# Attention scores: one Exp over four PSUM banks replaced by two Exps over two banks each

## The chip, the cores and the metric

The kernel runs on the 8 NeuronCores of one Trainium2 chip. Every core runs the same program on its own sequence of the batch; no data passes between cores. The metric is the device time of the slowest core, in microseconds (us).

## The reference

Input: x of 8 sequences x 4096 tokens x 1024 features, one sequence for each core. Two "sandwich" layers follow, and each sublayer is x = x + layernorm(sublayer(layernorm(x))): full softmax attention with rotary embedding, a low-rank gelu FFN, a circular-convolution ("bind/unbind") attention, and a coupled FFN. Only the first sublayer is touched here:

```python
q = q.reshape(b, s, H, HD).transpose(0, 2, 1, 3)      # H = 16, HD = 64, s = 4096
...
scores = jnp.einsum('bhqd,bhkd->bhqk', q, k) / jnp.sqrt(HD)
probs = jax.nn.softmax(scores, axis=-1)
ctx = jnp.einsum('bhqk,bhkd->bhqd', probs, v)
```

## The kernel before

Each engine has its own instruction list, filled in program order by `p.emit(engine, ...)`, and each list runs in that order. Waits between engines are semaphore waits written by hand (`p.emit`, L115, issues them ahead of the instruction). `p.fence(engine, sem)` (L126, L127) appends a DRAIN and then a NOP that increments a semaphore, so whoever waits for it starts after everything ahead of it on that engine is done.

`build_l0_attn` is the first sublayer. After the layernorm (xn^T goes to the DRAM tensor xnq) and the V stage (V for all heads goes to `vw`, 65 columns for each head, the 65th being ones, which gives the softmax denominator), it loops over 8 pairs of heads. For a pair it projects q and k (`qt`, `kt_`: two heads of 64 rows stacked on 128 partitions, 4096 tokens) and applies the rotary embedding. Then for each of 8 blocks `qb` of 512 queries it runs 16 steps `kc2`, each over 256 keys, as two chunks `kc` of 128 keys for two heads:

1. TensorE: four score matmuls (L1816), key chunk x head, 64 rows deep, 512 queries wide, into the four PSUM banks of `ps_sc` (128x2048). The two heads lie on different row halves of the array (`tile_position`). Then a fence.
2. ScalarE: one Exp (L1820) from `ps_sc` 128x2048 to the bf16 tile `pt` 128x2048.
3. TensorE: four P*V matmuls (L1839), each 128 rows deep, 65 columns of weights, 512 queries, accumulated over all 32 key chunks in `ps_cxA` (first head) and `ps_cxB` (second head). The first of them waits for the Exp.

The score matmuls of the next step stand behind the P*V matmuls of this step in TensorE's list. After the 16 steps a tail copies the two accumulators to `cstage` (L1844), transposes them in four pieces (L1854), divides by the denominators (L1862 to L1868) and stores `ctout`. In all there are 8 x 8 x 16 = 1024 steps. The four PSUM banks of `ps_sc`, two of `ps_cx` and two transpose banks fill the eight banks.

Of the kernel before, what the change touches and what calls it, by code (L numbers as in the profile page):

```python
# [8 lines left out]
F32 = mybir.dt.float32  # L9
BF16 = mybir.dt.bfloat16  # L10
AF = mybir.ActivationFunctionType
# [7 lines left out]
TB = 512  # L19
# [1500 lines left out]
def build_l0_attn(p, com, x_ap, y_ap, w, xnq_dram, ctx_dram, pref="t0"):  # L1520
# [5 lines left out]
    s_dv = p.sem(pref + "_dv")  # L1526
    s_ac = p.sem(pref + "_ac")
    s_mm = p.sem(pref + "_mm")
# [4 lines left out]
    def dvc(fn, wait=(), inc=s_dv):  # L1533
        p.emit("vector", fn, wait=list(wait) + [(s_dv, p.cnt(s_dv))], inc=inc)

    tring = TRing(p, pref)
    ps_sc = p.ps(pref + "_sc", [128, 2048], F32)
    ps_cxA = p.ps(pref + "_cxA", [128, 512], F32)
    ps_cxB = p.ps(pref + "_cxB", [128, 512], F32)

# [2 lines left out]
                                                 F32, side="right"))  # L1543
# [21 lines left out]
    HW_ = 65  # L1565

    with p.scope():
# [4 lines left out]
        for g in range(8):  # L1572
            gb = g % 2
            for t in range(TPB):
                gi = g * TPB + t
                wl = []
                if g >= 2:
# [3 lines left out]
                       wait=wl, inc=s_ld[gb], inck=16)  # L1581
            ldv = p.cnt(s_ld[gb])
            for t in range(TPB):
# [4 lines left out]
                       wait=[(s_ld[gb], ldv)], inc=s_dv)  # L1588
                p.emit("scalar", lambda E, x=xt, c=L.stats_q[:, gi:gi + 1]:
                       E.activation(sqdum[:], x, AF.Square, accum_out=c),  # L1590
                       wait=[(s_ld[gb], ldv), (s_ac, p.cnt(s_ac))], inc=s_ac)
# [6 lines left out]
            for t in range(TPB):  # L1598
# [4 lines left out]
                    wait=[(s_dv, finv)])  # L1603
            apply_done = p.fence("vector", s_dv)
            for c in range(8):
# [3 lines left out]
                if c == 0 and g >= 2:  # L1609
# [9 lines left out]
                   wait=[(s_dv, grp_apply[g])], inc=s_xw[gb], inck=16)  # L1619
# [5 lines left out]
    with p.scope():  # L1625
        blk = [p.sb(pref + f"_blk{i}", [128, 8 * TB], BF16) for i in range(2)]
        vw = p.sb(pref + "_vw", [128, 32 * 16 * HW_], BF16)
# [3 lines left out]
                                                    F32, side="right"))  # L1631
# [3 lines left out]
        for k in range(8):  # L1635
            bpar = k % 2
            wait = [(s_wcv, base_cv + k - 1)] if k >= 2 else [(s_wcv, base_cv)]
            p.emit("sync", lambda E, d=stg[:, bpar * D:(bpar + 1) * D],
                   sr=w["wv"][k * 128:(k + 1) * 128, :]: E.dma_start(d, sr),
                   wait=wait, inc=s_wl2[bpar], inck=16)  # L1640
            p.emit("vector", lambda E, d=wvb[:, k * D:(k + 1) * D],
                   sr=stg[:, bpar * D:(bpar + 1) * D]: E.tensor_copy(d, sr),
                   wait=[(s_wl2[bpar], p.cnt(s_wl2[bpar]))], inc=s_wcv)
# [5 lines left out]
        for tb in range(8):  # L1649
            gb = tb % 2  # L1650
            wl = [(s_mm, vt_mm[0])] if tb >= 2 else []
# [4 lines left out]
                   wait=wl, inc=s_xq[gb], inck=16)  # L1656
            ldq = p.cnt(s_xq[gb])
            for dc_ in range(8):
                psm = ps_sc[:, (dc_ % 2) * 512:(dc_ % 2) * 512 + 512]
                for c in range(8):  # L1660
                    wl = []
                    if c == 0:
                        wl = [(s_xq[gb], ldq), (s_ac, vtc_ac[0])]
                    p.emit("tensor", lambda E, o=psm,
                           l=wvb[:, c * D + dc_ * 128:c * D + (dc_ + 1) * 128],
                           r=blk[gb][:, c * TB:(c + 1) * TB],
                           st=(c == 0), sp=(c == 7):
                           E.matmul(o, l, r, start=st, stop=sp),  # L1668
                           wait=wl, inc=s_mm)
# [4 lines left out]
                       wait=[(s_mm, gv), (s_ac, p.cnt(s_ac))], inc=s_ac)  # L1674
                vtc_ac[0] = p.fence("scalar", s_ac)
                for t4 in range(4):
                    i, bank, freev = tring.next()
# [4 lines left out]
                           wait=[(s_ac, vtc_ac[0]), (s_dv, freev)], inc=s_mm)  # L1682
# [5 lines left out]
                                                 h=16, e=HW_)  # L1688
# [3 lines left out]
                           wait=[(s_mm, gv2), (s_dv, p.cnt(s_dv))], inc=s_dv)  # L1692
# [12 lines left out]
        for j, (key, dst) in enumerate((("rope_c", ropeC), ("rope_s", ropeS))):  # L1705
            wl = [] if j == 0 else [(s_wcv, p.cnt(s_wcv))]
# [4 lines left out]
                   inc=s_wcv)  # L1711
# [6 lines left out]
        qt = p.sb(pref + "_qt", [128, S], BF16)  # L1718
        kt_ = p.sb(pref + "_kt", [128, S], BF16)
        swb = p.sb(pref + "_swb", [128, S], BF16)  # L1720
        pt = p.sb(pref + "_pt", [128, 2048], BF16)
# [11 lines left out]
        for pair in range(8):  # L1733
# [62 lines left out]
                dvc(lambda E, dst=dst: E.tensor_add(dst[:], dst[:], swb[:]))  # L1796
            rope_dv[0] = p.fence("vector", s_dv)

            for qb in range(8):
                for kc2 in range(16):  # L1800
                    for sub in range(2):
                        kc = kc2 * 2 + sub
                        for hh, base in enumerate((0, 64)):
                            wl = []
                            if hh == 0 and sub == 0:
                                wl = [(s_ac, last_exp[0]),
                                      (s_dv, rope_dv[0])]
                            p.emit("tensor", lambda E,
                                   o=ps_sc[:, hh * 1024 + sub * 512:
                                           hh * 1024 + (sub + 1) * 512],  # L1810
                                   l=kt_[base:base + 64,
                                         kc * 128:(kc + 1) * 128],
                                   r=qt[base:base + 64,
                                        qb * TB:(qb + 1) * TB],
                                   tp=(base, 0):
                                   E.matmul(o, l, r, start=True, stop=True,  # L1816
                                            tile_position=tp),
                                   wait=wl, inc=s_mm)
                    gv = p.fence("tensor", s_mm)
                    p.emit("scalar", lambda E: E.activation(  # L1820
                        pt[:], ps_sc[:, 0:2048], AF.Exp, scale=0.125),
                           wait=[(s_mm, gv), (s_ac, p.cnt(s_ac))], inc=s_ac)
                    last_exp[0] = p.cnt(s_ac)
                    for sub in range(2):
                        kc = kc2 * 2 + sub
                        for hh, ps_cx in enumerate((ps_cxA, ps_cxB)):
                            h = pair * 2 + hh
                            wl = []
                            if hh == 0 and sub == 0:
                                wl = [(s_ac, last_exp[0])]  # L1830
                                if kc2 == 0:
                                    wl.append((s_dv, last_ctev[0]))
                            p.emit("tensor", lambda E, o=ps_cx[0:65, 0:TB],
                                   l=vw[:, kc * 1040 + h * HW_:
                                        kc * 1040 + (h + 1) * HW_],
                                   r=pt[:, hh * 1024 + sub * 512:
                                        hh * 1024 + (sub + 1) * 512],
                                   st=(kc == 0), sp=(kc == 31):
                                   E.matmul(o, l, r, start=st, stop=sp),  # L1839
                                   wait=wl, inc=s_mm)  # L1840
                pv_gv = p.fence("tensor", s_mm)
                for hh, ps_cx in enumerate((ps_cxA, ps_cxB)):
                    p.emit("vector", lambda E, hh=hh, ps_cx=ps_cx:
                           E.tensor_copy(cstage[0:65, hh * 512:hh * 512 + 512],  # L1844
                                         ps_cx[0:65, 0:TB]),
                           wait=[(s_mm, pv_gv), (s_dv, p.cnt(s_dv)),
                                 (s_cx, last_ctx_st[0])], inc=s_dv)
                cs_dv = p.fence("vector", s_dv)
                last_ctev[0] = cs_dv
                for t4 in range(TPB):  # L1850
                    i, bank, freev = tring.next()
                    for hh in range(2):
                        p.emit("tensor", lambda E, hh=hh, t4=t4, bank=bank:
                               E.transpose(bank[:, hh * 65:hh * 65 + 65],  # L1854
                                           cstage[0:65,
                                                  hh * 512 + t4 * 128:
                                                  hh * 512 + (t4 + 1) * 128],
                                           com.ident_f[0:65, 0:65]),
                               wait=[(s_dv, max(cs_dv, freev))] if hh == 0
                               else [], inc=s_mm)  # L1860
                    gv2 = p.fence("tensor", s_mm)
                    dvc(lambda E, bank=bank: E.reciprocal(  # L1862
                        rcl[:, 0:1], bank[:, 64:65]), wait=[(s_mm, gv2)])
                    dvc(lambda E, bank=bank: E.reciprocal(
                        rcl[:, 1:2], bank[:, 129:130]))
                    for hh in range(2):
                        dvc(lambda E, hh=hh, t4=t4, bank=bank:
                            E.tensor_scalar_mul(  # L1868
                                ctout[:, t4 * 128 + hh * 64:
                                      t4 * 128 + (hh + 1) * 64],  # L1870
                                bank[:, hh * 65:hh * 65 + 64],
                                rcl[:, hh:hh + 1]))
                    tring.free[i] = p.cnt(s_dv)
                ct_fence = p.fence("vector", s_dv)
                dst = ctx_dram[qb * TB:(qb + 1) * TB,
                               pair * 128:(pair + 1) * 128]
                p.emit("sync", lambda E, d=dst: E.dma_start(
                    d.rearrange("(t q) c -> q t c", q=128),
                    ctout.ap().rearrange("q (t c) -> q t c", c=128)),
                       wait=[(s_dv, ct_fence)], inc=s_cx, inck=16)  # L1880
                last_ctx_st[0] = p.cnt(s_cx)
# [8 lines left out]
    for g in range(8):  # L1890
        gb = g % 2
        for t in range(TPB):
            gi = g * TPB + t
            wl = []
# [264 lines left out]
```

How the kernel before makes its waits and increments, by code:

```python
        def f(E, pairs=pairs, fn=fn, hinc=hinc, inck=inck):  # L113
            for h, v in pairs:
                E.wait_ge(h, v)
            ins = fn(E)
            if hinc is not None:
                ins.then_inc(hinc, inck)
# [15 lines left out]
            def f(E, h=h, t=tgt, e=e):  # L134
                if e in ("vector", "scalar", "gpsimd"):
                    E.drain()
                E.nop().then_inc(h, 1)
                E.wait_ge(h, t)
```

## Time and profile before

| | |
|---|---|
| median of 3 runs | 13271.11 us (13252.63 to 13283.07) |
| the profiled execution | 13270.14 us |
| its span on the slowest core (core 1) | 13268.6 us |
| spans of the eight cores | 13185.8 to 13268.6 us |
| busy on core 1: PE, PEld, DVE, ACT | 44%, 14%, 24%, 24% of the span |
| mean granted TensorE clock, core 1 | 0.618 (0.50 is 1.2 GHz, 1.00 is 2.4 GHz) |

PE is TensorE's matmuls and PEld its weight loads; DVE is VectorE, ACT is ScalarE. A trailing q (PEq, PEldq, ACTq) is the engine's sequencer: drains, nops and semaphore waits. The end of a matmul is modelled, so from one matmul to the next the differences of start times are what is read. Idle time stands with the instruction that ended it, and `<-` names what released it.

### The profile page before, as it was taken

The numbers are of one execution on the slowest core, as the hardware profiler recorded it, in microseconds if no ns is written. First come the engines' busy times: TensorE is split into PE (matmuls) and PEld (weight loads), VectorE is DVE, ScalarE is ACT, GpSimd is POOL, SyncE is SP. The second block draws the span as 40 slices with busy tenths as digits, with TensorE's granted clock in tenths as the row PEclk, the third lists the DMA queues.
The fourth block names the chain that finished last, engine by engine and source line by source line (L and its number), as shares of the span: only waits on it lengthen the run. The fifth ranks groups of instructions, "written<-read, shape, count | busy, mean of one in ns | idle before, by whom it ended". The sixth has DMA issues, their size and how long they took to land.

```text
span 13268.6 us, 74860 instructions; the slowest of 8 cores (13185.8 to 13268.6 us)
## 1 busy us (share of the span) xinstructions
PE 5867.2 (44%) x19160; PEld 1889.7 (14%) x19160; DVE 3123.6 (24%) x4975; ACT 3185.8 (24%) x2665; POOL 28.6 (0%) x10
## 2 busy tenths in 40 slices
PE   2554545455454544545455056543322331444454
PEld 1111111111111111111111021111111110111121
DVE  4111010100101001010100332324454444133333
ACT  1003323233232323323233122201222222022221
POOL 0000000000000000000000000000000000000000
PEclk9665565655555555555555556676666665577776
DMA  2010010100101010010100401020000002100000
GB/s 80 26 51 3 4 30 3 31 4 4 30 4 31 3 32 3 4 30 3 31 4 3 174 36 39 32 70 24 15 13 13 22 10 84 65 13 26 13 26 13
DMA packets 209997, 364.63 MB, mean 27 GB/s; under 512 B 13123, under 2 KB 150469, under 8 KB 209103
## 3 DMA queue, kind: packets, MB, share of 16 engines
q1 hardware_dynamic: 209616, 359.83, 8.0%
q8 instruction: 204, 3.34, 0.1%
q14 instruction: 177, 1.45, 0.0%
HBM read 267.51 MB, written 92.27 MB: 27 GB/s over the span
## 4 chain that ended last, share of the span: by engine, by line
issue 35%; ACT 19%; DVE 14%; PEld 10%; PEldq 10%; DMA 7%; DVEq 1%; SPq 1%; PE 1%; ACTq 1%; POOLq 0%
ACT t_pt L1820 15%; PEldq L126 8%; PEldq L115 2%; DMA t_blk<-xnq 2%; DMA g_xg<-sc 1%; PEld t_cxB L1839 1%; PEld t_sc L1816 1%; DVE g_outT L983 1%; PEld t_cxA L1839 1%; DVE g_twscr L978 1%; DVE t_ctout L1868 1%; PEld g_pb L913 1%; PEld g_pa L913 1%; DVE t_cstage L1844 1%; DVEq L126 1%
## 5 line engine op out<-in xcount | busy, mean ns | idle before, releaser
L1820 ACT ACTIVATE t_pt<-t_sc 128x2048 bf16<-128x2048 f32 x1024 | 1922.9, 1878 | 4341.1 <-PEq L127 4341.0
L1839 PE MATMUL t_cxA<-t_pt,t_vw 128*65 128x512 bf16 x2048 | 1196.7, 584 | 2391.6 <-ACT t_pt L1820 2391.6
L1844 DVE COPY t_cstage<-t_cxA 65x512 f32<-65x512 f32 x64 | 44.0, 687 | 5078.2 <-PEq L127 5078.2
L1839 PE MATMUL t_cxB<-t_pt,t_vw 128*65 128x512 bf16 x2048 | 1219.1, 595 | 0.0
L1816 PE MATMUL t_sc<-t_qt,t_kt 64*128 64x512 bf16 x4096 | 1017.1, 594 | 234.9 <-DVEq L127 210.6
L1839 PEld LDWEIGHTS t_cxA<-t_pt,t_vw 128*65 128x65 bf16 x2048 | 304.1, 148 | 3478.5 <-issue 3462.2
L1240 PE MATMUL a_pa<-a_xnT,a_Aq 128*128 128x512 bf16 x256 | 74.1, 442 | 693.9 <-DVEq L127 683.0
L1839 PEld LDWEIGHTS t_cxB<-t_pt,t_vw 128*65 128x65 bf16 x2048 | 326.0, 159 | 231.0 <-issue 214.9
L913 PE MATMUL g_pa<-g_outB,g_w 128*128 128x512 bf16 x768 | 222.9, 442 | 295.7 <-DVEq L127 271.9
L463 PE MATMUL f_ph<-f_ptb,f_v 128*128 128x512 bf16 x512 | 248.0, 585 | 101.8 <-issue 76.7
L1778 PE MATMUL t_ptr<-t_blk,t_wqp 128*128 128x512 bf16 x512 | 137.5, 417 | 321.5 <-DMA t_blk<-xnq 309.6
L1668 PE MATMUL t_sc<-t_blk,t_wvb 128*128 128x512 bf16 x512 | 222.1, 613 | 117.5 <-DMA t_blk<-xnq 92.4
L1816 PEld LDWEIGHTS t_sc<-t_qt,t_kt 64*128 64x128 bf16 x4096 | 135.2, 105 | 968.2 <-issue 968.2
L1416 PE MATMUL a_pa<-a_xnT,a_dinv 128*128 128x512 bf16 x256 | 73.1, 437 | 404.1 <-DVEq L127 393.2
L1854 PE MATMUL t_ptr<-c_ident_f,t_cstage 65*128 65x65 f32 x512 | 115.6, 328 | 276.7 <-DVEq L127 140.5
L942 DVE TENSOR_SCALAR g_trow<-g_trow,g_scr 1x512 f32<-1x512 f32 x24 | 11.4, 474 | 864.7 <-ACTq L127 864.7
L468 ACT ACTIVATE f_htb<-f_ph,f_b1c 128x512 bf16<-128x512 f32 x256 | 176.3, 689 | 153.8 <-PEq L127 152.0
L913 PE MATMUL g_pb<-g_outB,g_w 128*128 128x512 bf16 x768 | 195.6, 401 | 31.4 <-issue 31.4
L1686 DVE CAST t_vw<-t_ptr 128x128 bf16<-128x128 f32 x256 | 75.3, 294 | 479.1 <-PEq L127 479.0
L918 ACT ACT_TABLE_LOAD x24 | 30.8, 1283 | 629.6 <-PEq L127 629.6
L1672 ACT ACTIVATE t_vtc<-t_sc,t_bvc 128x512 f32<-128x512 f32 x64 | 44.1, 689 | 573.8 <-PEq L127 573.8
L206 PE MATMUL f_ptr<-c_ones,f_brow 1*128 1x1 f32 x80 | 17.3, 347 | 358.6 <-POOLq L137 358.6
(343 smaller groups left out, 7128.2 us busy)
## 6 DMA issues: line engine op xcount, KB each, us to landing
t_blk<-xnq SPq DMA_DIRECT2D x72, 1024.0 KB, 5.3
g_xg<-sc SPq DMA_DIRECT2D x96, 512.0 KB, 3.3
t_xga<-x SPq DMA_DIRECT2D x32, 512.0 KB, 8.6
ctxd<-t_ctout SPq DMA_DIRECT2D x64, 256.0 KB, 2.3
t_xgb<-x SPq DMA_DIRECT2D x32, 512.0 KB, 7.4
t_cg<-ctxd SPq DMA_DIRECT2D x32, 512.0 KB, 8.0
sc<-t_xo SPq DMA_DIRECT2D x32, 512.0 KB, 4.3
f_xg<-sc SPq DMA_DIRECT2D x32, 512.0 KB, 6.4
```

The lines of the kernel that those rows point to most:

```text
L115: E.wait_ge(h, v)
L126: self.emit(eng, lambda E: E.drain())
L463: E.matmul(o, l, r, start=st, stop=sp),
L468: E.activation(d, s, AF.Gelu_apprx_tanh, bias=bc),
L913: E.matmul(o, l, r, start=st, stop=sp),
L978: sg=sg: E.scalar_tensor_tensor(tw_scr[:], i0, sg, p_cp[:, 0:TB], ALU.mult, ALU.mult),
L1668: E.matmul(o, l, r, start=st, stop=sp),
L1778: E.matmul(o, l, r, start=st, stop=sp),
L1816: E.matmul(o, l, r, start=True, stop=True, tile_position=tp),
L1820: p.emit("scalar", lambda E: E.activation(pt[:], ps_sc[:, 0:2048], AF.Exp, scale=0.125), wait=[(s_mm, gv), (s_ac, p.cnt(s_ac))], inc=s_ac)
L1839: E.matmul(o, l, r, start=st, stop=sp),
L1844: E.tensor_copy(cstage[0:65, hh * 512:hh * 512 + 512], ps_cx[0:65, 0:TB]),
```

## The change

`ps_sc` (128x2048) becomes two tiles `ps_sc2[0]` and `ps_sc2[1]` of 128x1024, two PSUM banks each. A step now covers one chunk of 128 keys instead of two: two score matmuls (one for each head) into the tile of slot `sl = kc % 2`, a fence, an Exp over 128x1024 into the half `sl` of `pt`, and two P*V matmuls. There are 32 such steps for each query block instead of 16. The wait ahead of the score matmuls is for the Exp that used the same slot two steps before (`exp_slot[sl]`), not for the last Exp. The order of emission stays: scores of a chunk, fence, Exp of the chunk, P*V of the chunk, then the scores of the next chunk. All matmuls keep their shapes, their number and their accumulation order for each bank. The V stage uses `ps_sc = ps_sc2[0]`, whose 1024 columns it already kept to.

```diff
-    ps_sc = p.ps(pref + "_sc", [128, 2048], F32)
+    ps_sc2 = [p.ps(pref + f"_sc{i}", [128, 1024], F32) for i in range(2)]
+    ps_sc = ps_sc2[0]
...
+            exp_slot = [0, 0]
             for qb in range(8):
-                for kc2 in range(16):
-                    for sub in range(2):
-                        kc = kc2 * 2 + sub
-                        for hh, base in enumerate((0, 64)):
-                            wl = []
-                            if hh == 0 and sub == 0:
-                                wl = [(s_ac, last_exp[0]),
-                                      (s_dv, rope_dv[0])]
...
+                for kc in range(32):
+                    sl = kc % 2
+                    psl = ps_sc2[sl]
+                    for hh, base in enumerate((0, 64)):
+                        wl = []
+                        if hh == 0:
+                            wl = [(s_ac, exp_slot[sl]), (s_dv, rope_dv[0])]
...
                     gv = p.fence("tensor", s_mm)
-                    p.emit("scalar", lambda E: E.activation(
-                        pt[:], ps_sc[:, 0:2048], AF.Exp, scale=0.125),
+                    p.emit("scalar", lambda E, sl=sl, psl=psl: E.activation(
+                        pt[:, sl * 1024:(sl + 1) * 1024], psl[:, 0:1024],
+                        AF.Exp, scale=0.125),
                            wait=[(s_mm, gv), (s_ac, p.cnt(s_ac))], inc=s_ac)
-                    last_exp[0] = p.cnt(s_ac)
-                    for sub in range(2):
-                        kc = kc2 * 2 + sub
-                        for hh, ps_cx in enumerate((ps_cxA, ps_cxB)):
...
+                    exp_slot[sl] = p.cnt(s_ac)
+                    last_exp[0] = exp_slot[sl]
+                    for hh, ps_cx in enumerate((ps_cxA, ps_cxB)):
+                        h = pair * 2 + hh
+                        wl = []
+                        if hh == 0:
+                            wl = [(s_ac, exp_slot[sl])]
...
```

## Rows read from the trace of the kernel before

**Rows 1.** Longest waits over the whole span: us in total, times, longest.
```profile
ACT t_pt L1820 <- PEq L127: 4341.0, 1023, 112.8
...
PE t_cxA L1839 <- ACT t_pt L1820: 2391.6, 1024, 3.6
...
PEld t_sc L1816 <- issue: 968.2, 1024, 27.1
```

**Rows 2.** Busy time by stretch: eight head pairs, first Exp to last; clock follows POOL.
```profile
1026.60:1711.10 684.50, 355.04 (x1072) 90.64 (x1072) 34.92 (x126) 238.55 (x128) 0.00 (x0) 0.54 0.01 3
...
6598.20:7288.80 690.60, 360.43 (x1072) 92.05 (x1072) 34.92 (x126) 238.61 (x128) 0.00 (x0) 0.53 0.01 3
sum 5472.90, PE 2833.97 PEld 727.74 DVE 279.35 ACT 1908.51 POOL 0.00; mean PE 354.25 PEld 90.97 DVE 34.92 ACT 238.56 POOL 0.00
```

**Rows 3.** Timeline of one step at 1.2 GHz: start, us, instruction, idle time before.
```profile
3010.24 1.03 PE L1816 MATMUL t_sc<-t_qt,t_kt 64*128 64x512 bf16 x4
3011.58 1.88 ACT L1820 ACTIVATE t_pt<-t_sc 128x2048 bf16<-128x2048 f32 x1 [3.30 <-PEq L127]
...
3013.60 0.61 PE L1839 MATMUL t_cxA<-t_pt,t_vw 128*65 128x512 bf16 x1 [2.33 <-ACT t_pt L1820]
...
3014.00 0.63 PE L1839 MATMUL t_cxB<-t_pt,t_vw 128*65 128x512 bf16 x1
...
3014.43 0.63 PE L1839 MATMUL t_cxA<-t_pt,t_vw 128*65 128x512 bf16 x1
...
3014.85 0.63 PE L1839 MATMUL t_cxB<-t_pt,t_vw 128*65 128x512 bf16 x1
...
3015.42 1.03 PE L1816 MATMUL t_sc<-t_qt,t_kt 64*128 64x512 bf16 x4
```

**Rows 4.** Chain that ended last, in that step: start, us, what.
```profile
3011.41 0.03 PEldq L127
...
3011.58 1.89 ACT t_pt L1820
```

**Rows 5.** ScalarE's groups by shape, whole span: count, busy us, mean ns, idle before.
```profile
L1260 ACT ACTIVATE a_n<-a_n 128x2048 f32<-128x2048 f32 x24 | 45.8, 1910 | 2.2
...
L1269 ACT ACTIVATE a_n<-a_n 1x512 f32<-1x512 f32 x48 | 30.3, 630 | 4.4
...
L1590 ACT ACTIVATE t_sqdum<-t_xga 128x1024 bf16<-128x1024 f32 x32 | 33.8, 1057 | 207.3 <-DMA t_xga<-x 205.1
```

**Rows 6.** Timeline of the step across a block's tail: two successive Exps.
```profile
3040.27 1.88 ACT L1820 ACTIVATE t_pt<-t_sc 128x2048 bf16<-128x2048 f32 x1 [3.30 <-PEq L127]
...
3051.97 1.88 ACT L1820 ACTIVATE t_pt<-t_sc 128x2048 bf16<-128x2048 f32 x1 [9.82 <-PEq L127]
```

**Rows 7.** Timeline of one step at 2.4 GHz.
```profile
3030.10 0.61 PE L1816 MATMUL t_sc<-t_qt,t_kt 64*128 64x512 bf16 x4
3031.00 1.88 ACT L1820 ACTIVATE t_pt<-t_sc 128x2048 bf16<-128x2048 f32 x1 [2.01 <-PEq L127]
...
3033.03 0.38 PE L1839 MATMUL t_cxA<-t_pt,t_vw 128*65 128x512 bf16 x1 [2.33 <-ACT t_pt L1820]
...
3033.24 0.38 PE L1839 MATMUL t_cxB<-t_pt,t_vw 128*65 128x512 bf16 x1
...
3033.98 0.81 PE L1816 MATMUL t_sc<-t_qt,t_kt 64*128 64x512 bf16 x4
```

**Rows 8.** Busy time by stretch: two successive stretches of one pair.
```profile
3034.30:3109.30 75.00, 39.46 (x116) 10.07 (x112) 4.99 (x18) 24.66 (x14) 0.00 (x0) 0.50 0.01 4
3109.35:3116.18 6.83, 2.77 (x16) 0.95 (x16) 0.00 (x0) 3.46 (x2) 0.00 (x0) 1.00 0.00 0
```

**Rows 9.** Low-rank FFN, matmuls in pairs (L510): timeline, then the same stretch's busy time.
```profile
7777.50 1.01 PE L510 MATMUL f_pa<-f_qtb,f_v 128*128 128x512 bf16 x2 [0.43 <-issue]
7778.94 1.01 PE L510 MATMUL f_pb<-f_qtb,f_v 128*128 128x512 bf16 x2 [0.43 <-issue]
...
7776.00:7783.20 7.20, 5.06 (x10) 0.68 (x10) 3.72 (x6) 0.00 (x0) 0.00 (x0) 0.50 0.00 0
```

**Rows 10.** All matmuls of that line: duration ns min, median, max.
```profile
L510 PE MATMUL f_pa<-f_qtb,f_v x64: 376/377/634, 7773.0 to 8668.6; 128*128 128x512 bf16 x64
```

More of the change, by code:

```diff
@@ L1797, in build_l0_attn @@
             rope_dv[0] = p.fence("vector", s_dv)
+            exp_slot = [0, 0]
             for qb in range(8):
-                for kc2 in range(16):
-                    for sub in range(2):
-                        kc = kc2 * 2 + sub
-                        for hh, base in enumerate((0, 64)):
-                            wl = []
-                            if hh == 0 and sub == 0:
-                                wl = [(s_ac, last_exp[0]),
-                                      (s_dv, rope_dv[0])]
[L1808 to L1818, printed above, removed]
@@ new lines, in build_l0_attn @@
+                for kc in range(32):
[5 more added lines that the diff above has]
+                            wl = [(s_ac, exp_slot[sl]), (s_dv, rope_dv[0])]
+                        p.emit("tensor", lambda E,
+                               o=psl[:, hh * 512:(hh + 1) * 512],
+                               l=kt_[base:base + 64,
+                                     kc * 128:(kc + 1) * 128],
+                               r=qt[base:base + 64, qb * TB:(qb + 1) * TB],
+                               tp=(base, 0):
+                               E.matmul(o, l, r, start=True, stop=True,
+                                        tile_position=tp),
+                               wait=wl, inc=s_mm)
@@ L1824, in build_l0_attn @@
-                    for sub in range(2):
-                        kc = kc2 * 2 + sub
-                        for hh, ps_cx in enumerate((ps_cxA, ps_cxB)):
[L1827 to L1840, printed above, removed]
+                    exp_slot[sl] = p.cnt(s_ac)
@@ new lines, in build_l0_attn @@
+                    last_exp[0] = exp_slot[sl]
[4 more added lines that the diff above has]
+                            wl = [(s_ac, exp_slot[sl])]
+                            if kc == 0:
+                                wl.append((s_dv, last_ctev[0]))
+                        p.emit("tensor", lambda E, o=ps_cx[0:65, 0:TB],
+                               l=vw[:, kc * 1040 + h * HW_:
+                                    kc * 1040 + (h + 1) * HW_],
+                               r=pt[:, sl * 1024 + hh * 512:
+                                    sl * 1024 + (hh + 1) * 512],
+                               st=(kc == 0), sp=(kc == 31):
+                               E.matmul(o, l, r, start=st, stop=sp),
+                               wait=wl, inc=s_mm)
```

## The prediction

> **What bounds the kernel now.** I read the page first: no engine is busy for half of the span, so waits set the time and not the throughput of an engine. The list of waits then shows where [rows 1]: ScalarE waits 4341 us for TensorE's sequencer ahead of the Exp, and TensorE waits 2392 us, 1024 times, for the Exp ahead of the first P*V matmul. The two stand still in turn: this is one serial chain and not two overlapping engines. The score matmuls wait 1024 times for nothing but their own issue. When they come up, the Exp that they are told to wait for is done, because the P*V matmuls ahead of them in the same list have already waited for it. The busy table by stretch gives the size: from first Exp to last, the eight head pairs take 5472.9 us together at a granted clock of 0.53 to 0.56 [rows 2], some 41% of the span. All that the change touches lies in these stretches.
>
> The timeline of one step at the 1.2 GHz level [rows 3] gives four pieces that follow each other:
> scores to Exp 1.34 us (3010.24 to 3011.58), the Exp 1.88, the Exp's end to the first P*V matmul 0.14 (3013.46 to 3013.60), and P*V to the next scores 1.82 (3013.60 to 3015.42). The sum is 5.18 us, which is the step. Within them one matmul of 512 columns streams in 0.43 us (3014.00 to 3014.43). The two heads' score matmuls run side by side: four of them span 1.03 us, which is one stream of 0.43 and the last one's length of 0.6.
>
> **The change, part by part.** It does not alter the order. In TensorE's list the scores of the next chunk still stand behind the P*V of this chunk, which waits for this chunk's Exp. Queued behind that wait are the other P*V matmul, both next score matmuls and the fence on which the next Exp depends, so nothing of chunk k+1 can run under the Exp of chunk k, whatever buffer is free. The second score tile removes the wait for the last Exp, and that wait ends no idle time in any row [rows 1]: removing it is worth 0. What is left is that each step of 5.18 us becomes two half steps, each with its own fence, Exp start and hand-offs.
>
> One half step at 1.2 GHz, from the four pieces:
> - Scores to Exp: one pair of streams less, 1.34 - 0.43 = 0.91. The drain, the nop and ScalarE's two waits stay whole.
> - The Exp over 1024 columns: the same function ran over 512 and 2048 columns elsewhere in 630 and 1910 ns [rows 5], 0.833 ns for each column, so 1.88 - 1024 x 0.000833 = 1.03 (1.025).
> - Exp to P*V: 0.14, unchanged.
> - P*V to scores: two streams less, 1.82 - 0.85 = 0.97 (the 0.43 and 0.42 between the second and the fourth). The two semaphore waits ahead of the scores are as many for each half step as they were for each step, so their cost is inside this piece.
>
> The sum is 3.045 us, two are 6.09, and the step grows by 0.91. Over 8 x 8 x 16 = 1024 steps this is **+932 us**. The work that is split (streams, columns of the Exp) sums to the same as before; the 0.91 is the fixed part, paid twice: 0.17 for starting an Exp, 0.14 after it, and 0.60 on TensorE's side (0.48 from the last score stream's end to the Exp, 0.12 between P*V and scores).
>
> **The clock.** Some steps run at 2.4 GHz. The timeline of one [rows 7] gives pieces of 0.90, 1.88, 0.15 and 0.95, a step of 3.88. How many are there? All at 1.2 GHz, a pair would hold 120 steps of 5.18 and 7 steps across a block's tail of 11.70 [rows 6], 703.5 us; the mean of the eight is 5472.9 / 8 = 684.1 [rows 2]. The high level gives back 19.4 us for each pair, **155 us** in all. The mean step is thus 5.18 - 155/1024 = 5.03, and about 0.15/1.30 = 12% of the steps run at the high level. The rows show it come in short stretches, 6.83 us at 1.00 after 75 us at 0.50 [rows 8].
>
> Does this survive? No row of before shows the changed pattern, so I bound it. Nothing kept costs the 155 us; the same 12% kept would be worth 0.12 x 1.30 x 1024 = 160 us (a changed step at 2.4 GHz is 4.79, below). Before each rise TensorE streams six times 0.43 = 2.56 of every 5.18 us, in one run of P*V and scores; after the change it is 2.56 of 6.09, in runs half as long. Nearest is the FFN stretch where matmuls come in pairs [rows 9]: there TensorE streams two matmuls in every 1.44 us, more densely than the changed loop would, and the granted clock stays at 0.50 for 7.2 us. I take nothing kept, **+155 us**.
>
> **Smaller prices.** The V stage keeps its columns. The four banks are the same, the two halves of `pt` lie where the whole did, and each P*V weight load starts during the matmul ahead of it as now. The first two score groups of a pair have no Exp to wait for: they follow the rotary embedding and had nothing to wait for before. The block's tail starts after the last P*V as it did. All of these are 0; were one of them not hidden, it would cost about a hand-off of 0.14 us in at most 64 places, 9 us. The more than 1024 additional drains, nops and Exps also have to be fetched; no row of before shows ScalarE or TensorE wait for code in this loop, so I add nothing.
>
> **Sum.** 13,270 (the profiled execution; the median, 13,271, is the same) + 932 + 155 = **14,357 us**, +8.2%.
>
> Bounds. The Exp could be dearer: the 128x1024 Square takes 1057 ns [rows 5], 0.03 more on 2048 Exps, +66. It can't be half of 1.88 (-176), because the 630 ns for 512 columns are well above a quarter of 1910. The first stream in a run shows a distance of 0.40 rather than 0.43 (3013.60 to 3014.00); if that is what a pair of score streams saves, the step grows by +61 us in all. So the top is 14,357 + 66 + 61 = 14,484. At the bottom stands the kept clock, 14,197, and some of the cheaper hand-off below.
>
> **A rule weighed.** The row: from the last score matmul's modelled end (3011.27) to TensorE's release of the Exp (3011.41) are 0.14 us [rows 3, 4], behind four matmuls that each increment the semaphore. The Trainium skill, "TensorE: Matmul & The Clock Gate", Part 3, the section on the per-tile semaphore tail, has the increments of matmuls that run together queue up, 26.3 ns for each increment and 4.7 for each tile. By it a fence behind two matmuls comes 62 ns sooner than one behind four, and the sum would be 14,357 - 2048 x 0.062 = 14,230 us, an estimate from that page. No row of before has two score matmuls ahead of a fence, so the sum goes by the rows.
>
> **Rivals.**
> *The clock rises (faster).* Pauses between bursts shrink: TensorE's longest pause goes from 2.33 us by the modelled end [rows 3] to about 2.33 - 0.85 = 1.48. If the chip answers to that, the whole loop runs at 2.4 GHz. From rows 7 with a stream of 0.21, a half step is 0.69 + 1.03 + 0.15 + 0.53 = 2.395, a step 4.79 against 5.03 now: 1024 x -0.24 = -246, **13,024 us**. For it speaks that the FFN's matmul pairs, with pauses of 0.43, ran at the high level in most blocks (median 377 ns) [rows 10]; against it, that in the stretch of rows 9 they did not, at denser work. It decides only if over (6.09 - 5.03)/1.30 = 82% of the steps are high, against 12% now. Chance 0.05. The same page's advice in "Why this matters for your kernels", that short idle gaps keep throughput up, points this way; by it alone the time would be the 13,024.
>
> *Real double buffering (faster).* If the scores of k+1 ran under the Exp of k, TensorE alone would set the half step: 0.97 + 0.43 = 1.40, a step of 2.80, 1024 x (2.80 - 5.03) = -2284, **10,986 us**. It needs TensorE to take matmuls ahead of a blocked one; rows 1 and 3 show 1024 steps in list order and none ahead. Chance 0.02.
>
> *A cheaper hand-off (slower still).* If the 0.14 us of rows 3 and 4 are what four matmuls cost the fence and two cost little, up to 2 x 0.14 x 1024 = 287 us go: 14,070, or **14,213** with half of it. Against: a drain behind two matmuls still waits for the end of a stream. Chance 0.06.
>
> **How the numbers follow.** Forecast 0.84 (14,357, own range 14,197 to 14,484); cheaper hand-off 0.06; clock 0.05; overlap 0.02; costs above the top, such as code fetch, 0.02; no visible change 0.01. The range from 14,150 to 14,485 holds the forecast's cases and half of the cheaper hand-off, and leaves out the rest: some 0.13, plus what a mis-sized term may cost. Faster by more than 0.2% (27 us, about what a measurement of this kernel can tell): 0.07; within: 0.01; slower: 0.92.
>
> **What would show it.** 2048 Exps of 1.02 to 1.06 us; ScalarE waiting for TensorE's sequencer and TensorE for the Exp about 2048 times each; in the timeline a half step of 3.05 us with one Exp between scores and P*V and nothing of TensorE under it; a granted clock near 0.50 within the pairs, whose eight stretches sum to some 6560 us; nothing changed outside. Wrong would be: scores starting during an Exp, a clock well above 0.56 in the loop, or a wait ahead of the score matmuls for an Exp.

## The result, and the profile after

The changed kernel takes 14,388.3 us (median of 8 runs, 14,359.6 to 14,403.0) against 13,269.8 us of the kernel before (8 runs): ratio 1.0842, 95% interval 1.0828 to 1.0855. It is 8.4% slower; 14,357 had been predicted.

The longest waits of the profiled execution (14,379.98 us, slowest core 7), as in [rows 1]:

```profile
ACT t_pt L1819 <- PEq L127: 5284.9, 2047, 115.3
...
PE t_cxA L1838 <- ACT t_pt L1819: 3019.2, 2041, 2.7
...
PEld t_sc L1815 <- issue: 1847.0, 2048, 27.1
```

Both engines still wait for each other in turn, twice as often. Against core 1 of before, ScalarE's waiting grew by 944 us and TensorE's waiting for the Exp by 628 us. Nothing waits for an Exp ahead of the scores, as before.

The busy table of the eight head pairs on core 1, the core of [rows 2] (the value after POOL is the granted clock):

```profile
1028.40:1853.90 825.50, 415.38 (x1076) 83.53 (x1076) 34.92 (x126) 261.30 (x256) 0.00 (x0) 0.50 0.01 3
...
7574.80:8400.20 825.40, 414.47 (x1076) 82.85 (x1076) 34.93 (x126) 261.25 (x256) 0.00 (x0) 0.50 0.01 3
sum 6603.60, PE 3318.44 PEld 664.74 DVE 279.37 ACT 2090.20 POOL 0.00; mean PE 414.80 PEld 83.09 DVE 34.92 ACT 261.27 POOL 0.00
```

The clock stands at 0.50 in every pair, where it was 0.53 to 0.56. A stretch from first to last Exp now holds one half step more than the steps of before did, 8 x 3.05 = 24 us, which the 6,560 us of the prediction leave out; the pairs thus took 6603.6 - 5472.9 - 24 = 1107 us more.

The timeline of a half step, as in [rows 3] (core 7):

```profile
2995.10 0.61 PE L1815 MATMUL t_sc<-t_qt,t_kt 64*128 64x512 bf16 x2
2996.01 1.02 ACT L1819 ACTIVATE t_pt<-t_sc 128x1024 bf16<-128x1024 f32 x1 [2.02 <-PEq L127]
...
2997.18 0.61 PE L1838 MATMUL t_cxA<-t_pt,t_vw 128*65 128x512 bf16 x1 [1.47 <-ACT t_pt L1819]
...
2997.58 0.63 PE L1838 MATMUL t_cxB<-t_pt,t_vw 128*65 128x512 bf16 x1
...
2998.14 0.60 PE L1815 MATMUL t_sc<-t_qt,t_kt 64*128 64x512 bf16 x2
```

All Exps of the loop, as in [rows 5] (count, busy us, mean ns, idle before):

```profile
L1819 ACT ACTIVATE t_pt<-t_sc 128x1024 bf16<-128x1024 f32 x2048 | 2095.1, 1023 | 5284.9 <-PEq L127 5284.9
```

The pieces of the half step are 0.91, 1.02, 0.15 and 0.96 us, together 3.04. While the Exp runs, from 2996.01 to 2997.03, no matmul starts, although the other score tile is free.

### The profile page after: what moved, and what is told of

It is laid out like the page before. It is cut to its first block, busy times and chain, and to the rows that moved or that the text cites. A ratio compares the mean times of both kernels' runs of the same rounds, so it can differ in the third digit from the quotient of the medians.

```text
span 14378.5 us, 83037 instructions; the slowest of 8 cores (14337.0 to 14378.5 us)
## 1 busy us (share of the span) xinstructions
PE 6313.5 (44%) x19160; PEld 1814.9 (13%) x19160; DVE 3125.2 (22%) x4975; ACT 3355.9 (23%) x3689; POOL 28.6 (0%) x10
## 4 chain that ended last, share of the span: by engine, by line
issue 30%; PEldq 19%; ACT 19%; DVE 13%; PEld 8%; DMA 7%; DVEq 1%; ACTq 1%; SPq 1%; PE 1%; POOLq 0%
PEldq L126 16%; ACT t_pt L1819 15%; PEldq L115 3%; DMA t_blk<-xnq 2%; PEld t_cxA L1838 2%; DMA g_xg<-sc 1%; DVE g_outT L983 1%; DVE g_twscr L978 1%; DVE t_ctout L1867 1%; DMA t_cg<-ctxd 1%; PEld g_pb L913 1%; PEld g_pa L913 1%; DVE t_cstage L1843 1%; PEldq L127 1%; DVEq L126 1%
## 5 line engine op out<-in xcount | busy, mean ns | idle before, releaser
L1819 ACT ACTIVATE t_pt<-t_sc 128x1024 bf16<-128x1024 f32 x2048 | 2095.1, 1023 | 5284.9 <-PEq L127 5284.9
L1838 PE MATMUL t_cxA<-t_pt,t_vw 128*65 128x512 bf16 x2048 | 1245.1, 608 | 3030.2 <-ACT t_pt L1819 3019.2
L1815 PE MATMUL t_sc<-t_qt,t_kt 64*128 64x512 bf16 x4096 | 1244.8, 604 | 235.6 <-DVEq L127 210.6
L1838 PE MATMUL t_cxB<-t_pt,t_vw 128*65 128x512 bf16 x2048 | 1297.4, 634 | 0.0
L1838 PEld LDWEIGHTS t_cxA<-t_pt,t_vw 128*65 128x65 bf16 x2048 | 267.1, 130 | 4004.8 <-issue 4004.8
L1815 PEld LDWEIGHTS t_sc<-t_qt,t_kt 64*128 64x128 bf16 x4096 | 217.3, 101 | 1847.0 <-issue 1847.0
```

Source lines behind the costliest of these rows:

```text
L1815: E.matmul(o, l, r, start=True, stop=True, tile_position=tp),
L1819: p.emit("scalar", lambda E, sl=sl, psl=psl: E.activation(pt[:, sl * 1024:(sl + 1) * 1024], psl[:, 0:1024], AF.Exp, scale=0.125), wait=[(s ...
```

## The experiments

Each run was timed against the kernel before on the same chip. The theory: the list order keeps the loop serial, so the fixed part of a step is paid twice, and the thinner work loses the clock's high level. The rivals are those of the prediction, and for the fixed part the question which of its pieces carries it.

**E1: two Exps in the order of before.**

```diff
-                    p.emit("scalar", ... activation(pt[:], ps_sc[:, 0:2048], AF.Exp, ...),
+                    for o_ in (0, 1024):
+                        p.emit("scalar", ... activation(pt[:, o_:o_ + 1024],
+                            ps_sc[:, o_:o_ + 1024], AF.Exp, ...),
```

> The kernel before, with its Exp of 128x2048 issued as two of 128x1024 back to back; four score matmuls, one fence and four P*V matmuls for a step as before. Theory (the fixed part of a step is paid twice, and of it 0.17 us is the start of an Exp, 0.60 us TensorE's side): only the second Exp's start and its wait for the first are added, 0.17 us plus under 0.1 us for the wait, some 0.25 us for each of 1024 steps, 13,270 + 260 = about 13,530 us, with the steps at the 2.4 GHz level still there. Rival (the smaller Exp is what costs, TensorE's hand-off is cheap): about all of the 0.91 us of a step, 14,200 us.

Measured: 13,413.8 us against 13,262.7, ratio 1.0119 (1.0104 to 1.0134), +151. The timeline has one row for the two Exps, the busy table gives one pair (clock after POOL; 0.59 to 0.61 in the others):

```profile
2996.54 2.14 ACT L1821 ACTIVATE t_pt<-t_sc 128x1024 bf16<-128x1024 f32 x2 [3.30 <-PEq L127]
```
```profile
6710.00:7411.10 701.10, 337.00 (x1072) 86.35 (x1072) 34.94 (x126) 261.19 (x256) 0.00 (x0) 0.60 0.01 3
```

The Exps together take 2.14 us instead of 1.88, 0.26 more where some 0.25 was expected, 266 us over 1024 steps. But the clock rose from 0.53 - 0.56 to 0.60 with no work added to TensorE, and gave the difference from 266 to 151, some 115 us, back. TensorE's pause before P*V even grew, from 2.33 to 2.58 us. So Exp starts are the smaller part of the price, and the rival falls. Why a longer step has more of the clock's high level was not tried.

**E2: the old wait.** `wl = [(s_ac, last_exp[0]), ...]` in place of `exp_slot[sl]`.

> The changed kernel with the score matmuls waiting for the last Exp again, as before the change; the two score tiles stay. Theory (the P*V matmuls ahead of them in TensorE's list have waited for that Exp already, so the wait on the slot is worth nothing): no difference from the changed kernel, 14,388 us within 0.2%. Rival (the second score tile already lets some scores or weight loads start early): slower by up to the 0.14 us of a hand-off in each of 2048 half steps, 14,670 us.

Measured: 14,393.2 us (14,373 to 14,399), against the changed kernel's 14,388. The wait on the slot is worth nothing.

**E3: the scores one chunk ahead.**

```diff
+                scores_exp(0)            # scores, fence and Exp of a chunk
                 for kc in range(32):
-                    ...scores, fence, Exp of kc...
+                    if kc + 1 < 32:
+                        scores_exp(kc + 1)
                     ...P*V of kc...
```

> The changed kernel with one change of order: in TensorE's list the scores, fence and Exp of chunk k+1 stand ahead of the P*V matmuls of chunk k. Theory (the order of the list is what keeps the two score tiles from overlapping): TensorE then sets the half step with 0.97 us from P*V to scores and 0.75 us from scores to the end of the fence, some 0.1 us of waits, 1.85 us at 1.2 GHz instead of 3.05, about 11,930 us; at 2.4 GHz ScalarE would be near its own limit of some 1.2 us, and the time some 10,700 us. Rival (Exp and TensorE hinder each other, or the drain makes the order worthless): 14,000 us or more.

Measured: 11,726.0 us, ratio 0.8847 (0.8828 to 0.8865), between the 11,930 and the 10,700 expected for the two levels of the clock. The timeline, and the busy table of one pair:

```profile
3001.44 0.61 PE L1845 MATMUL t_cxA<-t_pt,t_vw 128*65 128x512 bf16 x1 [0.36 <-issue]
...
3002.41 0.61 PE L1815 MATMUL t_sc<-t_qt,t_kt 64*128 64x512 bf16 x2
3003.32 1.02 ACT L1819 ACTIVATE t_pt<-t_sc 128x1024 bf16<-128x1024 f32 x1 [0.91 <-PEq L127]
...
3003.38 0.61 PE L1845 MATMUL t_cxA<-t_pt,t_vw 128*65 128x512 bf16 x1 [0.36 <-issue]
```
```profile
1036.90:1541.60 504.70, 375.04 (x1073) 79.80 (x1074) 34.94 (x126) 261.23 (x257) 0.00 (x0) 0.58 0.01 4
```

A half step at 1.2 GHz is 1.94 us (3001.44 to 3003.38), and TensorE no longer waits for the Exp but for its own fence: 0.97 us for P*V, 0.97 for scores and fence. The same tiles, with only the list order changed, are worth 2,660 us; in part this is the clock, 0.58 in this pair instead of 0.50.

**E4, E5, E6: unread matmuls in the pause.** The clock's part: work is put under the Exp, with its results read by nobody.

```diff
+                    for f_ in range(N):     # E4: 2, E5: 5 (changed kernel); E6: 8 (before)
+                        p.emit("tensor", lambda E, f_=f_:
+                               E.matmul(tring.banks[f_ % 2][0:65, 0:TB],
+                                        vw[:, 0:HW_], qt[:, 0:TB], ...
```

> The changed kernel with two more matmuls of 512 columns in each half step, behind the score fence and ahead of the wait for the Exp, into the transpose banks, which nobody reads before they are written again; all of the computation stays. Their 0.86 us at 1.2 GHz fit under TensorE's idle 1.47 us. Theory on the clock (the changed loop lost its steps at 2.4 GHz because TensorE streams less densely, and denser work brings them back): most half steps fall to 2.4 us, about 14,388 - 2048 x 0.65 = 13,060 us. Rival (the clock does not answer to TensorE's own work here): 14,388 us, or slower by what of the extra matmuls is not hidden.

Measured: 14,284.2 us, ratio 1.0774 (1.0756 to 1.0791). The busy table of three pairs:

```profile
1030.50:1854.30 823.80, 669.33 (x1585) 132.55 (x1586) 34.94 (x126) 261.12 (x256) 0.00 (x0) 0.51 0.01 3
2888.70:3683.70 795.00, 620.08 (x1587) 127.55 (x1588) 34.94 (x126) 261.22 (x256) 0.00 (x0) 0.58 0.01 3
7503.50:8332.30 828.80, 677.27 (x1587) 132.70 (x1588) 34.93 (x126) 261.17 (x256) 0.00 (x0) 0.50 0.01 3
```

The size was missed: two matmuls bring the high level back only in places, and the last pair has none. In it TensorE hardly pauses, 0.23 us before P*V, and the clock stays at 0.50:

```profile
7904.66 0.61 PE L1845 MATMUL t_cxA<-t_pt,t_vw 128*65 128x512 bf16 x1 [0.23 <-ACT t_pt L1819]
```

This run alone did not tell the theories apart.

> The changed kernel with five unread matmuls of 512 columns in each half step, behind the score fence and ahead of the wait for the Exp (two of them raised the clock only in few half steps, which ran 2.4 us). All of the computation stays. Theory on the clock (TensorE's own work decides the level: at 2.4 GHz the five take 1.07 us and fit under the pause, and they keep the level up once it is reached): nearly all half steps at 2.4 us, 14,388 - 2048 x 0.65 = some 13,060 us. Rival (the level doesn't answer to work in the pause): at 1.2 GHz the five take 2.13 us, about 1 us more than the pause, and the time is about 16,400 us.

Measured: 13,204.0 us, ratio 0.9953 (0.994 to 0.9967). A pair, and a half step:

```profile
1039.60:1713.80 674.20, 572.31 (x2350) 191.52 (x2349) 34.92 (x126) 261.35 (x256) 0.00 (x0) 0.96 0.01 3
```
```profile
3001.84 1.24 PE L1827 MATMUL t_ptr<-t_qt,t_vw 128*65 128x512 bf16 x5 [0.21 <-issue]
3001.93 1.02 ACT L1819 ACTIVATE t_pt<-t_sc 128x1024 bf16<-128x1024 f32 x1 [1.36 <-PEq L127]
...
3004.32 1.02 ACT L1819 ACTIVATE t_pt<-t_sc 128x1024 bf16<-128x1024 f32 x1 [1.36 <-PEq L127]
```

The granted clock is 0.96, the half step 2.39 us, as the prediction's rival has it for 2.4 GHz (2.395), and five matmuls that do nothing useful make the changed kernel 1,184 us faster.

> The kernel before with eight such unread matmuls in each step. Theory: its steps go to the 3.9 us that its few steps at 2.4 GHz have, 13,265 - 1024 x 1.13 = some 12,110 us; and against the run above, the changed loop is then slower by 2 x 2.4 - 3.9 = 0.9 us a step, again the fixed part paid twice, now at the same level of the clock. Rival: at 1.2 GHz the eight take 3.4 us, 1.4 us more than the pause, some 14,700 us.

Measured: 12,302.1 us, ratio 0.928 (0.9251 to 0.9309), with clocks of 0.93 and 0.94 in two pairs:

```profile
5721.40:6282.50 561.10, 469.25 (x2089) 176.88 (x2090) 34.94 (x126) 238.45 (x128) 0.00 (x0) 0.93 0.01 4
```

E5 and E6 differ by 902 us, 0.88 a step, where 0.9 was expected: with the clock high on both sides, the changed loop is slower than the old one by the fixed part alone. Both runs are some 140 to 190 us above what was expected of them. The traces place 142 us of this in the first half step of each query block in E5, which takes 4.60 us on average instead of 2.39, and 150 us in the first step of each block in E6, 6.24 us instead of 3.89. A row of E5 shows why:

```profile
1124.22 2.31 PE L1827 MATMUL t_ptr<-t_qt,t_vw 128*65 128x512 bf16 x5 [1.16 <-DVEq L127]
```

The five run at 1.2 GHz there, 2.31 us and not 1.24, and they start late, as the edit has them wait until the tail has read the transpose banks. Both runs pay this about alike, so it hardly touches their difference.

**E7: no drain, scores ahead.** `gv = p.cnt(s_mm)` in place of `p.fence("tensor", s_mm)` in `scores_exp`.

> The order with the scores one chunk ahead, and the Exp waits for the last score matmul's own semaphore increment instead of a drain and a nop behind it. Theory (TensorE's side of the hand-off, the drain above all, is the larger part of the fixed price): TensorE no longer stops between scores and P*V; a half step at 1.2 GHz falls from 1.93 to about 1.5 us, at 2.4 GHz ScalarE's 1.1 us bounds it, some 11,000 us. Rival (the drain only shows the end of the streams and costs nothing): 11,726 us.

Measured: 10,655.6 us, ratio 0.8033 (0.8021 to 0.8045), 344 us below the 11,000 expected. Four Exps in one timeline row, and the busy table of one pair:

```profile
2980.55 4.40 ACT L1819 ACTIVATE t_pt<-t_sc 128x1024 bf16<-128x1024 f32 x4
```
```profile
1044.20:1402.00 357.80, 262.71 (x1072) 69.86 (x1073) 34.95 (x126) 260.96 (x256) 0.00 (x0) 0.88 0.02 6
```

Four of 1.02 in 4.40 us: ScalarE bounds these half steps, one in (4.40 - 1.02) / 3 = 1.13 us.

**E8: one increment fewer.** `inc=s_mm if hh == 1 else None` on the changed kernel's score matmuls.

> The changed kernel with the semaphore increment taken off the first of the two score matmuls; the second one and the fence keep theirs. Theory (the hand-off ends with the drain behind the last stream, however many increments there were): 14,388 us within 0.2%. Rival (increments of matmuls that run together queue up, 26 ns each by the Trainium skill's page on TensorE and the clock gate): 2048 x 0.026 = 54 us less, 14,334 us.

Measured: 14,327.9 us (14,325 to 14,351), ratio 1.0802 (1.0787 to 1.0817), 60 us less than the changed kernel, whose interval (from 1.0828) lies above. The timeline:

```profile
3002.91 0.61 PE L1815 MATMUL t_sc<-t_qt,t_kt 64*128 64x512 bf16 x2
3003.79 1.02 ACT L1819 ACTIVATE t_pt<-t_sc 128x1024 bf16<-128x1024 f32 x1 [2.00 <-PEq L127]
```

Scores to Exp are 0.88 us, not 0.91. My theory fell here: 60 / 2048 = 29 ns go with one increment, close to the 26 ns of the rule that the prediction weighs.

**E9: no drain, serial order.** The edit of E7 on the changed kernel alone.

> The changed kernel in its own serial order, with the Exp waiting for the last score matmul's increment instead of the drain and nop behind it. Theory (the fixed price of a half step is a row of short hand-offs, of which the drain and nop are one): in the run with the scores ahead and no drain the Exp's wait ends 0.45 us after the last score matmul's start at 2.4 GHz, against 0.57 with drain and nop, so each half step gets 0.12 us shorter, 14,388 - 2048 x 0.12 = 14,140 us. Rival (the drain and nop are most of TensorE's 0.30 us a half step): 13,780 us. Rival (they cost nothing): 14,388 us.

Measured: 14,134.5 us, ratio 1.0653 (1.0628 to 1.0677):

```profile
3002.06 1.02 ACT L1819 ACTIVATE t_pt<-t_sc 128x1024 bf16<-128x1024 f32 x1 [1.90 <-PE t_sc L1815]
...
3004.98 1.02 ACT L1819 ACTIVATE t_pt<-t_sc 128x1024 bf16<-128x1024 f32 x1 [1.90 <-PE t_sc L1815]
```

The half step is 2.92 us. Drain and nop are worth 0.12 us of a half step's fixed price, no more, so in the serial loop they are not the larger part that E7's theory took them for. Between E3 and E7 they are worth 1,070 us: there TensorE bounds the loop and stands still behind the fence (E3's rows), and the clock rises too, to 0.88 and 0.84 in the first two pairs, against 0.58 and 0.64 in E3. How much of the 1,070 us is the clock's was not taken apart.

**E10: also no wait of an Exp for the Exp before.** `wait=[(s_mm, gv)]` alone.

> The order with the scores one chunk ahead, no drain, and without the Exp's wait for the Exp before it (each writes the other half of the tile; they run in order on one engine). Theory (ScalarE now bounds the half step at 1.115 us, of which 0.09 lie between two Exps because of that wait): the gap goes where TensorE is ready in time, up to 2048 x 0.09 = 190 us, 10,470 to 10,600 us. Rival (TensorE bounds it at 1.1 us): 10,656 us.

Measured: **10,561.5 us, ratio 0.7963 (0.7948 to 0.7977)**, the best version, 20% faster than the kernel before and within the range expected. A timeline row, and the wait of ScalarE over the whole span (us, times, longest):

```profile
3040.57 1.94 ACT L1819 ACTIVATE t_pt<-t_sc 128x1024 bf16<-128x1024 f32 x2 [0.27 <-PE t_sc L1815]
```
```profile
ACT t_pt L1819 <- PE t_sc L1815: 1508.4, 986, 113.9
```

Two Exps now start 0.92 us apart, but about every second one waits for TensorE again (986 of 2048), so only half of the 190 us came.

**E11: E10 with one unread matmul.**

> As the run without the Exp's own wait, with one unread matmul of 512 columns ahead of each P*V pair; all of the computation stays. Theory (TensorE's denser work holds the clock at 2.4 GHz, where 0.88 before in the loop): the half steps of 1.2 us and more go, about 150 us less than without it, if the 0.21 us fit into TensorE's slack. Rival (TensorE has no slack left, its 1.1 us bound it): 2048 x 0.2 = 400 us more, 10,900 us.

Measured: 10,674.0 us (10,616 to 10,723), ratio 0.803 (0.7988 to 0.8072). No gain: neither the 150 us less of the theory came nor the 400 more of the rival. A stretch of core 1 and one of its pairs (clock after POOL):

```profile
3009.20:3014.40 5.20, 5.20 (x21) 1.56 (x20) 0.00 (x0) 4.17 (x5) 0.00 (x0) 0.81 0.00 2
...
1524.60:1917.10 392.50, 351.61 (x1329) 108.43 (x1328) 34.95 (x126) 260.08 (x256) 0.00 (x0) 0.76 0.02 5
```

The clock did not hold at 1.00; it stood at 0.81 in this stretch, and the pair took 392.5 us. That is not all of it: two pairs of the same core at 0.89 and 0.90 took 354.5 and 352.9 us, where two pairs of E10 (core 5) took 346.8 and 348.6 us at 0.89.

## Why the prediction was right

1. *Serial order, the removed wait worth 0.* Shown: E2 puts the wait back and the time stays, E3 turns the order around and the two tiles overlap.
2. *The half step of 3.045 us.* Shown in the timeline: 0.91, 1.02, 0.15 and 0.96 against 0.91, 1.03, 0.14 and 0.97. E5 and E6 show the same price at the clock's high level, 0.88 us a step. The Exp's slope from the rows of the same function in another stage gave its length to 2 ns (1.023 against 1.025).
3. *What the fixed 0.91 is made of.* 0.17 for the Exp's start is shown by the Exps' lengths (2 x 1.023 - 1.878). Drain and nop are 0.12 of a half step (E9), one of two increments 0.03 (E8). What remains is the end of the stream, the semaphore hops and the weight load behind P*V; I did not take them apart.
4. *The clock: nothing kept.* Shown, 0.50 in all pairs. That enough added work on TensorE raises it is shown by E5 and E6; E4's two matmuls hardly did so. The prediction read the loss from the density of TensorE's streams. E1, where the share of steps at 2.4 GHz rose although TensorE streams 2.56 of 5.44 us and no longer of 5.18, shows that density alone does not tell it. That the loop would lose the whole high level was therefore less safe than its 155 us suggested, and that this term came out is in part luck.
5. *The weighed rule.* The way from the last pair of scores to the Exp did not shrink by the 62 ns of the Trainium skill's rule ("TensorE: Matmul & The Clock Gate", Part 3, per-tile semaphore tail). By the starts of the matmuls in the traces it was 0.93 us before (3010.64 to 3011.58) and is 0.91. Even these 0.02 us may be no shorter hand-off: the first two starts of a run lie 0.40 us apart and later ones 0.43 [rows 3], so the starts are no surer than that. But the increment that E8 takes off the pair was worth 29 ns. A reading that fits both, not tested: only the increments of matmuls that end together queue up, and four matmuls in two pairs have no more of these behind the last stream than two have.
6. *The sum.* +932 and +155 were forecast, 1,087. On core 1 the span went from 13,268.6 to 14,357.1, +1,088.5: +1,107 within the pairs and some 18 less elsewhere, so that the sum is met within 2 us is chance. The slowest core is another one now (core 7, 14,378.5), which makes most of the 31 us by which the median lies above 14,357. Within the pairs 34 half steps are longer by 0.28 us, some 10 us together, as here, where the Exp's idle time is 2.30 and not 2.02:

```profile
2165.89 1.02 ACT L1819 ACTIVATE t_pt<-t_sc 128x1024 bf16<-128x1024 f32 x1 [2.30 <-PEq L127]
```

They come after 43 and 85 Exps in turn. The trace before has 15 such steps, in the same turn, so this is one more price that goes with the number of Exps. The prediction put nothing for it, and what it is was not tried.

Of the rivals, the rise of the clock and real overlap did not happen, and E5 and E3 show what brings each about: enough more work on TensorE, or another order. The cheaper hand-off, 0.07 to 0.14 us a half step, did not happen either.

## What to carry to other kernels

Two buffers overlap nothing as long as the consumer of chunk k stands ahead of the producer of chunk k+1 in one engine's list: turn the order first, and look in the timeline for whether anything runs under the wait. In a serial loop of two engines, halving the piece pays every hand-off twice; count them from one step's rows before splitting. When a loop slows TensorE's work down, read the granted clock as a term of its own, since steps at the high level can go with it.

## What the runs showed of the hardware that was not expected

- Matmuls with unread results made the kernel faster: five for each half step raised the granted clock from 0.50 to 0.96 and took 1,184 us off. Short pauses were not enough: TensorE's pause before P*V fell from 2.33 to 1.47 us with the change, and the clock from 0.53 - 0.56 to 0.50; in E4's last pair the pause was 0.23 us, and the clock stood at 0.50 there too. The Trainium skill's advice in "TensorE: Matmul & The Clock Gate", "Why this matters for your kernels", is to leave no long idle gaps between matmul bursts, lest throughput drop. That short gaps also bring the high level back, as the prediction's rival took it, these runs do not bear out.
- In E11 the clock stood at a third value, 0.81. In the profiled execution the cores of one die, 0 to 3, took 10,689 to 10,720 us, those of the other 10,576 to 10,620. The Trainium skill, "TensorE: Matmul & The Clock Gate", Part 1, the box on the peak-current limiter, names 13/16 of the clock for a whole die once three of its cores run dense matmuls. The trace agrees with the value; that this is the cause was not tried. By the clock records the four cores were not alike: between the first Exp and the last, cores 0 and 1 stood at 0.81 for 1,113 and 1,122 us, cores 2 and 3 for 558 and 541.
- One semaphore increment on the first of two matmuls that run together costs 29 ns on the path behind them (E8).
